# The subtraction of the query maximum as an adding DMA instead of a tensor operation

## The diff under test

All 128 SUB stages become DMAs issued from GpSimd's queue, which add NMB (broadcast over the 4 parts of a unit) to the slot in place. Each slot has its own semaphore, which ScalarE's exponential waits on. VectorE's SUB is gone. NMB's buffer is now written again once the older group's units have been used by TensorE. In the planner SUB has a span of 1.0 us and lands 4.0 us later; the ranks, leads and the choice of which units ScalarE copies are new (78 of 128 before, 60 after, so 18 more on VectorE). GpSimd's D stages are left as they were.

```diff
-SUB_V = ((1, 3, 4, 5, 6), (4, 5), (1, 3, 4, 7), (0, 1, 2, 3, 5, 7), (1, 2, 3, 5, 6), (0, 1, 2, 3, 5, 6, 7), (1, 2, 3, 4, 5, 7), (0, 2, 4, 5, 6))
-CP_A = ((0, 1, 3, 4, 5, 6, 7), (1, 2, 3, 4, 6, 7), (0, 1, 7), (0, 2, 4, 5, 6, 7), (3,), (0, 2, 4, 6, 7), (0, 2, 4, 7), (0, 1, 2, 3, 4, 5, 7))
+CP_A = ((1, 2, 3, 4, 5, 6, 7), (1, 4, 6), (4, 5, 6), (0, 1, 2, 6, 7), (0, 2, 6, 7), (0, 1, 2, 4, 6), (1, 3, 6), ())
...
-RANK = {"TR": 0.57, "C": 2.35, "QK": 0, "PV": 3.81, "T": 2.7, "Z": 0.51, "EX": 3.09, "D": 1.93, "Ev": 1.65, "CP": 0, "SUB": 6.32, "Eq": 2.44, "L": 3.74, "F1": 1.95}
-
-LEAD = (-8.3, 21.9, 4.7, 22.0, 14.9, 17.5, 31.0, 3.5)
-HOLD = (2.5, -36.8, -16.4, -11.3, -29.1, 0.3)
+RANK = {"TR": 1.03, "C": 2.27, "QK": 2.01, "PV": 6.95, "T": 0, "Z": 2.43, "EX": 3.53, "D": 0, "Ev": 4.95, "CP": 6.38, "SUB": 13.6, "Eq": 9.29, "L": 2.08, "F1": 0.92}
+
+LEAD = (-227.4, 144.2, 121.2, 26.4, -4.2, 176.2, 32.1, 13.2)
+HOLD = (14.0, -271.1, -105.7, -339.8, -269.7, -132.7)
...
-            if e == "POOL":
+            if e == "POOL" and key[0] != "SUB":
                 port[e] = at + span
...
-                behind = [("DVE", "X2", q), sub(P - 1) if P else None]
-                put(*sub(P)[:2], (P,), 1.135 if sub_on_vector(P) else 2.9, behind, RANK["SUB"] + LEAD[c])
+                behind = [("DVE", "X2", q), sub(P - 1) if P else None, copied(P)]
+                put("POOL", "SUB", (P,), 1.0, behind, RANK["SUB"] + LEAD[c], 4.0)
...
             if q >= 2:
-                behind += [sub((q - 1) * UPQ - 1)]
+                behind += [("PE", "PV", (q - 1) * UPQ - 1)]
...
                 z = scores(P).rearrange("p u (i q) -> p (u i) q", i=2)
-                pool.tensor_tensor(z, z, NMB[:, q % 2, None, :].to_broadcast([128, 4, QW]), ALU.add).then_inc(s_sg, 1)
+                pool.dma_start(z, NMB[:, q % 2, None, :].to_broadcast([128, 4, QW]), accum_op=ALU.add).then_inc(s_sd[P % NRING], 16)
...
             def EX(P):
-                if sub_on_vector(P):
-                    act.wait_ge(s_sv, at["sv", P])
-                else:
-                    act.wait_ge(s_sg, at["sg", P])
+                act.wait_ge(s_sd[P % NRING], 16 * (P // NRING + 1))
                 z = scores(P)
...
-                held = [at["sg", P] for P in range((q - 2) * UPQ, (q - 1) * UPQ) if not sub_on_vector(P)] if q >= 2 else []
-                if held:
-                    dve.wait_ge(s_sg, max(held))
+                if q >= 2:
+                    dve.wait_ge(s_pv, UPQ * (q - 1))
                 v.tensor_copy(NMB[:, q % 2, :], y[:, 0:QW]).then_inc(s_wf, 1)
-
-            def SUB(P):
-                q = P // UPQ
-                dve.wait_ge(s_wf, at["wf", ("X2", q)])
-                if copy_on_scalar(P):
-                    dve.wait_ge(s_ca, at["ca", P])
-                else:
-                    dve.wait_ge(s_cv, at["cv", P])
-                z = scores(P).rearrange("p u (i q) -> p (u i) q", i=2)
-                v.tensor_tensor(z, z, NMB[:, q % 2, None, :].to_broadcast([128, 4, QW]), ALU.add).then_inc(s_sv, 1)
```

More of the change, by code:

```diff
@@ L127, in conv_before @@
     return max((i for i in range(max(0, P - 2), P) if conv_bank(i) == conv_bank(P)), default=None)
-def sub_on_vector(P):
-    return P % UPQ in SUB_V[P // (2 * UPQ)]
 def copy_on_scalar(P):
     return P % UPQ in CP_A[P // (2 * UPQ)]
-SUB_V = ((1, 3, 4, 5, 6), (4, 5), (1, 3, 4, 7), (0, 1, 2, 3, 5, 7), (1, 2, 3, 5, 6), (0, 1, 2, 3, 5, 6, 7), (1, 2, 3, 4, 5, 7), (0, 2, 4, 5, 6))
-CP_A = ((0, 1, 3, 4, 5, 6, 7), (1, 2, 3, 4, 6, 7), (0, 1, 7), (0, 2, 4, 5, 6, 7), (3,), (0, 2, 4, 6, 7), (0, 2, 4, 7), (0, 1, 2, 3, 4, 5, 7))
+CP_A = ((1, 2, 3, 4, 5, 6, 7), (1, 4, 6), (4, 5, 6), (0, 1, 2, 6, 7), (0, 2, 6, 7), (0, 1, 2, 4, 6), (1, 3, 6), ())
 PE_PACE = 1.05
@@ L195, in shares @@
         if me[0] == "DVE":
-            return me[1] in ("Z", "SUB", "K", "X0", "Ea", "Ev", "Eq", "FAd")
+            return me[1] in ("Z", "K", "X0", "Ea", "Ev", "Eq", "FAd")
         return me[0] == "POOL"
@@ L290, in count_events @@
                 self.mark("mk", key[1])
-            elif key[0] == "SUB":
-                self.mark("sv", key[1])
             elif key[0] == "Z" and key[2] == SLOTS - 1:
@@ L305, in count_events @@
                 self.mark("th", key[1:])
-        for key in self.taken["POOL"]:
-            if key[0] == "SUB":
-                self.mark("sg", key[1])
 LN_USES = [("F3", c) for c in range(NCH)] + [("g1", c) for c in range(NCH)]
@@ L321, in sub @@
     def sub(P):
-        return ("DVE" if sub_on_vector(P) else "POOL", "SUB", P)
+        return ("POOL", "SUB", P)
     def copied(P):
@@ L710, in hybrid_kernel @@
         s_rm = sem("conv_max_of_partition_ready")
-        s_sv = sem("conv_max_subtracted_by_vector")
-        s_sg = sem("conv_max_subtracted_by_pool")
+        s_sd = [sem(f"conv_max_subtracted_in_slot{i}") for i in range(NRING)]
         s_pe = sem("conv_probs_ready")
@@ L1667, in g12 @@
                 last.then_inc(s_pl, 1)
-            play("DVE", {"K": K, "Z": Z, "C": C, "CP": CP, "MX": MX, "X0": X0, "X1": X1, "X2": X2, "SUB": SUB, "F1": F1, "F2": F2, "F3": F3,
+            play("DVE", {"K": K, "Z": Z, "C": C, "CP": CP, "MX": MX, "X0": X0, "X1": X1, "X2": X2, "F1": F1, "F2": F2, "F3": F3,
                   "FA": FA, "FB": FB, "FAd": FAd, "L1": L1, "L2": L2, "L3": L3, "L4": L4, "L5": L5, "G1": G1, "G2": G2, "G3": G3,
```

## What the kernel has to compute

```python
x = _gn(x)                                    # group norm
e1 = prelu(w1 @ x + b1)                       # 64 x 4096
e2 = prelu(w2 @ x + b2)                       # 64 x 4096
asm = prelu(wa @ x + ba)                      # 128 x 4096
score = softmax(einsum('nci,ncj->nij', e1, e2), axis=2)
x = x0 + einsum('nij,ncj->nci', score, asm)
# layer 1, on normed tokens t = ln(x)
th = tanh(f[:, :, None, :] + g[:, None, :, :] + b1)
e = exp(einsum('bija,a->bij', th, w2)) * tril(ones, -1)
t = t + (e / (sum(e) + 1e-10)) @ ln(t)
t = t + experts(ln(t))                        # 64 experts, top 8 tokens each
```

## The kernel as it stood

| what | value |
|---|---|
| time, median of 2 executions | 1606.73 us (1578.62 to 1634.84) |
| profiled execution, its own time | 1579.21 us |
| span of its slowest core | 1577.4 us (cores: 1558.6 to 1577.4) |
| TensorE (PE) busy | 1330.8 us, 84% |
| VectorE (DVE) busy | 1260.5 us, 80% |
| ScalarE (ACT) busy | 1278.6 us, 81% |
| GpSimd (POOL) busy | 258.5 us, 16% |
| DMA, mean over the span | 28 GB/s |

### Profiler output for the unedited kernel

How to read it: one execution, slowest core, us unless ns; L and a number is a source line. 1 busy time by engine, 2 the same in 40 slices (tenths; PEclk the granted TensorE clock), 3 DMA queues, 4 the chain that set the end, 5 groups by cost and what they waited for, 6 DMA issues and landing times. The chain is left out here.

```text
span 1577.4 us, 33899 instructions; the slowest of 8 cores (1558.6 to 1577.4 us)
## 1 busy us (share of the span) xinstructions
PE 1330.8 (84%) x14688; PEld 561.2 (36%) x14688; DVE 1260.5 (80%) x2074; ACT 1278.6 (81%) x1025; POOL 258.5 (16%) x139
## 2 busy tenths in 40 slices
PE   4699999899999999898899998877777777777877
PEld 2344445344334443333333332222222222222344
DVE  6986887589998888898898888789877767777861
ACT  3353632999998999899989989989999999999800
POOL 2123242022222112112131312220000000000000
PEclk9987879999999999999999877798999999999979
DMA  3000000000000000000000060001000000000086
GB/s 99 1 2 22 2 8 22 9 15 9 2 22 2 9 21 2 15 15 2 2 15 1 2 200 14 0 22 47 1 1 1 1 1 28 1 1 1 17 299 187
DMA packets 10564, 44.05 MB, mean 28 GB/s; under 512 B 1200, under 2 KB 1200, under 8 KB 6960
## 3 DMA queue, kind: packets, MB, share of 16 engines
q1 hardware_dynamic: 10256, 41.36, 8.2%
q10 hardware_dynamic: 160, 0.52, 0.1%
HBM read 36.64 MB, written 5.24 MB: 27 GB/s over the span
## 5 line engine op out<-in xcount | busy, mean ns | idle before, releaser
L1374 DVE TENSOR_SCALAR nh_slots_and_score_slots<-_query_part_then_e_twice,key_part 128x1024 f32<-128x1024 f32 (+17 forms) x1072 | 663.7, 675 | 149.2 <-PE ps L1065 148.6
L974 ACT ACTIVATE nh_slots_and_score_slots<-nh_slots_and_score_slots 128x4096 f32<-128x4096 f32 (+15 forms) x268 | 707.4, 2706 | 31.3 <-DVE nh_slots_and_score_slots L1374 31.0
L1065 PE MATMUL ps<-nh_slots_and_score_slots,packed 128*32 128x512 f32 (+3 forms) x4352 | 519.3, 584 | 123.9 <-ACT nh_slots_and_score_slots L974 106.0
L1065 PEld LDWEIGHTS ps<-nh_slots_and_score_slots,packed 128*32 128x32 f32 x4352 | 119.0, 112 | 404.5 <-ACT nh_slots_and_score_slots L974 205.1
L980 ACT ACTIVATE nh_slots_and_score_slots<-_query_part_then_e_twice,key_part 128x512 f32<-128x512 f32 (+19 forms) x400 | 260.8, 707 | 2.4 <-PE ps L1065 2.4
L1047 PE MATMUL ps<-nh_slots_and_score_slots,asm_tokens 128*32 128x256 f32 x2816 | 184.0, 406 | 10.1 <-ACT nh_slots_and_score_slots L1005 10.1
L928 POOL TENSOR_TENSOR context_and_exp_sums<-context_and_exp_sums,exp_scores 128x512 f32<-128x512 f32 (+7 forms) x59 | 98.1, 1663 | 510.3 <-ACT exp_scores L991 360.9
L1111 PE MATMUL ps<-_query_part_then_e_twice,e_even_and_odd_blocks 64*64 64x256 f32 x2048 | 148.8, 408 | 26.2 <-DVE conv_small_buffers L1408 20.6
L1047 PE MATMUL ps<-exp_scores,normed_tokens 128*32 128x512 f32 (+3 forms) x1152 | 140.4, 592 | 20.1 <-DVE exp_scores L1350 18.3
L1005 ACT ACTIVATE nh_slots_and_score_slots<-nh_slots_and_score_slots 128x1024 f32<-128x1024 f32 x88 | 91.8, 1049 | 67.8 <-DVE nh_slots_and_score_slots L1440 38.5
L1408 DVE TENSOR_TENSOR conv_small_buffers<-conv_small_buffers,ps 128x1024 f32<-128x1024 f32 x96 | 116.3, 1212 | 17.7 <-ACT nh_slots_and_score_slots L997 12.9
(11 more groups left out here) (179 smaller groups left out, 1160.1 us busy)
## 6 DMA issues: line engine op xcount, KB each, us to landing
nh_slots_and_score_slots<-in_up_w SPq DMA_DIRECT2D x7, 1024.0 KB, 9.5
y_scratch<-residual_chunks SPq DMA_DIRECT2D x16, 256.0 KB, 2.2
residual_chunks<-y_scratch SPq DMA_DIRECT2D x15, 256.0 KB, 3.2
_query_part_then_e_twice<-in_up_w SPq DMA_DIRECT2D x3, 1024.0 KB, 14.3
_query_part_then_e_twice<-in_x SPq DMA_DIRECT2D x4, 512.0 KB, 7.4
residual_chunks<-in_x SPq DMA_DIRECT2D x8, 256.0 KB, 4.0
more_score_slots<-in_up_w SPq DMA_DIRECT2D x2, 1024.0 KB, 8.2
conv_small_buffers<-in_up_w SPq DMA_DIRECT2D x2, 1024.0 KB, 8.1
```

The source lines that it names most:

```text
L974: nc.scalar.activation(z, z, ACT.Tanh).then_inc(s_th, 1)
L1065: last = mm(PS[32 * k:32 * k + 32, blk.bank + h, lo - CHUNK * h:hi - CHUNK * h], w2k[:, g, :], tanh_slots(R)[:, k, lo:hi], start=(g == 0), ...
L1374: last = v.tensor_scalar(tanh_slots(R)[:, k, q:blk.width], query_part(CHUNK * blk.c + q, CHUNK * blk.c + blk.width), KB[:, kg:kg + 1], Non ...
```

## Forecast, written ahead of the run

Up to about 900 us TensorE, ScalarE and VectorE share the limit, behind 1000 us ScalarE's tanh. From 1579 us, 25 of TensorE idle time and 4 for ScalarE's fewer copies come off: 1550 us, range 1510 to 1600.

## On the chip

The kernel now needs 6.1% more time.

The changed kernel took 1677.82 us (median of 9 executions) against 1581.51 us (median of 8) for the kernel before: a ratio of 1.061, with an interval of 1.060 to 1.063. It is 6% slower. The medians in this document take in all executions, some of which ran with one die at a lower clock; the ratios leave those out and are what the comparisons go by. Each ratio is to the kernel before as it was timed in the same session: its median was 1594.34 us beside the runs with 4096 bytes alone, with the added wait, with the planner's 5.75 us and with a tensor operation, and 1590.99 us beside the runs with 2304 bytes and with the planner's 5.75 us and 4096 bytes together.

What follows compares the result with a forecast made beforehand.

Steps and rivals of the forecast that it cites:

- So the DMAs overlap and this latency should be hidden: Adding DMAs in the stretch to 900 us: with some 53 us per group of 8 and 4 spare slots, their latency costs nothing, save perhaps at the start.
- The upper estimate for one DMA: Time for one adding DMA of 512 KB to land: at most 9 us, four times a plain 256 KB store's 2.2 us.
- a budget of 53 us for each group of 8 units: Time each group of 8 has for its adding DMAs: some 53 us, taken as 840 us over 16 groups.
- The strongest way to the other side: Adding DMAs pass singly at over 6 us, or GpSimd issues slowly; TensorE waits: about 1630 us; slower by over 2% had 0.22.
- VectorE's relief: VectorE work up to 900 us: 109.4 us of subtractions leave, 18 copies give back 21.9 us, so 87.5 us less.
- The gain from that relief: Up to 900 us: about 25 us saved, from 25 to 76 us of TensorE idle time that could be won.
- 4 more for ScalarE: ScalarE makes 18 fewer copies, which was to take a few us, counted as 4, off the kernel's time.
- all idle time of TensorE: Up to 900 us TensorE does the same work; only its idle time, 3 to 9 us per 100, can be won.
- nothing changes in the tail: Behind 1000 us ScalarE's tanh is the limit, busy 100.00 of 100 us, so that part stays as it was.

## Afterwards

### Why the prediction was wrong

The prediction was 1550 us, with a range of 1510 to 1600, and the changed kernel took 1677.82. The main cause of the outcome is that GpSimd's queue held one adding DMA at a time. The next one began 5.72 us or more after the one before, while the orders of all engines had been planned for DMAs that occupy the queue for 1.0 us. With 2304 bytes of descriptor space in each partition in the place of 2048, and nothing else changed, two were in flight and the kernel took 1549.12 us, 0.975 of the kernel before (which took 1591 to 1594 us beside these runs); with 4096 bytes, but each DMA made to wait for the landing of the one before, it took 1716.58 us, 1.073 of it.

- "So the DMAs overlap and this latency should be hidden" is the step that failed. The upper estimate for one DMA, 9 us, was about right (5.6 us in the median and 9.5 at most; 12.8 at most with three in flight). But the step concluded that the DMAs would overlap from a budget of 53 us for each group of 8 units (256 queries against all keys) and 4 spare slots alone, and nothing in the trace of the kernel before showed a DMA of this queue. They did not overlap. ScalarE's exponential waited 230.7 us for landings, where it had waited 84.5 us for subtractions, and the first attention's last subtraction began 110 us later, at 1000.0 and not at 889.9 us.
- The budget was itself the wrong measure. 8 x 5.75 = 46 us does fit into 53 us, and still the kernel was slower. The DMAs stood in fixed orders that expected each within about 5 us of its issue and the next 1 us behind, so an engine that came to a late exponential or product stood still with other work behind it in its order. Only telling the planner 5.75 us, with the DMAs as slow as they were, gave 1607.73 us, 1.008 of the kernel before.
- The strongest way to the other side was the right one, DMAs one after another, at too small a price: 3 us of TensorE's time for each of 16 groups, 50 us in all. It was 1677.8 - 1581.5 = 96 us, 6 us for each group, and the DMAs came every 5.75 us at best, not at the over 6 us that this way had named. The prediction gave slower by over 2% a chance of 0.22.
- VectorE's relief was put at 87.5 us and measured at 1260.5 - 1134.1 = 126.4 us. Nearly all of the rest is in its adds for the tanh attention (the larger group of them 663.7 us busy before and 625.1 after). Fewer tensor operations of GpSimd run beside them; that this is the reason is likely and not tested by itself.
- The gain from that relief was put at 25 us and 4 more for ScalarE. Where the DMAs overlap there is a gain, and a larger one: with 4096 bytes 1594.3 - 1550.2 = 44 us. How much of it is VectorE's relief and how much the new ranks, leads and copies is not shown, as no run changed one without the other. Nor is it all idle time of TensorE, as the prediction had it. On the slowest cores TensorE is busy between 100 and 400 us for 278.5 us (3678 matmuls) before, 228.3 us (3036) in the changed kernel, and 276.9 us (4024) with room for three DMAs, at granted clocks of 0.88, 0.91 and 0.99. From 61 us to the last subtraction its idle time fell from 70 us before to 57 us with room for three, and its busy time from 759 to 746 us. On core 0, whose clock from 100 to 400 us was 0.96 already before, it was idle time alone: from 100 us to the end of the subtractions 76 us idle before and 51 with room for three, at 714 us busy in both.
- That nothing changes in the tail was nearly right: 688 us from the last subtraction's start to the end before, 675 us after.

The descriptors live in a ring in SBUF that GpSimd writes, by the Trainium skill (DMA: Bandwidth & Descriptors, SWDGE vs HWDGE vs iDMA). The runs agree, in that the bytes given to it limit what is in flight: one adding DMA with 2048, two with 2304, three with 4096. The Trainium skill (DMA: Bandwidth & Descriptors, Anatomy of one DMA) has a fit for a DMA of this path, 2.0 us plus the bytes over 436 GB/s, which gives an estimate of 3.2 us for 512 KB. The adding ones here took 5.4 us at least, and the measurement decides.

### What to carry to other kernels

Before work moves to a DMA queue of GpSimd, ask how many of its transfers fit into the queue's descriptor space at once, and look in the first trace at the distance between issues: where it equals the time to landing with no semaphore named, the queue is holding one at a time. The cure may be a few hundred bytes. In a kernel whose orders are fixed ahead of time, a wrong figure for a stage's pace can cost more than the slow stage does. Here DMAs one at a time took the ratio to the kernel before from 0.972 to 1.008 where the planner had the right figure, and the wrong figure took it on to 1.061.

### What the runs showed of the hardware that was not expected

- One adding DMA of 512 KB, in rows of 1 KB from a repeated source, took more than 1024 and at most 1152 bytes of each partition of the descriptor space, if all of that space serves them: one and not two went in 2048, two in 2304, three and not four in 4096.
- It landed after 5.4 us at least and 5.6 us in the median when alone. With room for two the median was 6.4 us, and for three 8.1 us, at one in about 3.3 us where they follow closely. For this kernel's time two are as good as three.
- VectorE's adds of 128x512 took 816 ns in the mean with all 128 subtractions as tensor operations of GpSimd, 644 ns with 48 of them in the kernel before, 562 ns with adding DMAs one at a time and 540 ns with up to three in flight. The Trainium skill (SBUF — State Buffer, SBUF: two separate sides) has a pair of ports that VectorE and GpSimd lock against each other; the order of these four numbers agrees with it.
